# A graph network of four layers: the two node matrices built by frames of four edge tiles in order, relation rows made first in pairs, compared column numbers in a PSUM bank

## The chip, the cores and the metric

One core of a Trainium2 chip runs the whole program. The metric is the device time of one execution in microseconds (us), lower is better. The engines are PE (matmul), PEld (PE's weight load), DVE (VectorE), ACT (ScalarE), POOL (GpSimd) and SP (SyncE, which here only issues DMAs).

## What is computed

There are 3125 nodes of 64 features and 103125 edges (50000 drawn edges in both directions and one loop at each node), sorted by target node (`dst`). An edge has a source, one of 16 relation types and a weight.

```
x = ln(x + segment_sum(x[src] @ W0[etype], dst))
x = ln(x + concat(segment_sum(x[src], dst) / max(deg, 1), x) @ W1.T + b1)
x = ln(x + segment_sum(x[src] * w, dst))
y = feats(A x, A^2 x, A^3 x, A^4 x) @ fc.T + bias, where A v = segment_sum(v[src] * w, dst)
x = ln(x + prelu(y))
```

`feats` are absolute differences of the powers. Layer 0 needs, for each edge, a row of the table x @ W0[r] (one of 16 x 3125 rows). All later layers use two matrices, one of edge counts and one of edge weights, by source and target node.

## The kernel before

Nodes are cut into CH = 25 chunks of PC = 125. The edges are cut into 806 tiles of 128 in their sorted order, an edge on each partition.

**Preparation.** SP loads x, the relation weights (L408), then the edge arrays (L411 to L415) and small weights (to L424). DVE computes for each edge the row number in the relation table, the source's place in its chunk (`lo`), and the key dst * 25 + source chunk (L669 to L679), each laid out with 128 edges of a tile along the free axis. PE turns these arrays (L1015) so that a tile's edges lie along the partitions, and ACT copies them out (L554). Then PE makes the relation table, chunk by chunk (L1047: two f32 matmuls of 64 x 512 a chunk), ACT copies a chunk out (L561) and issues its store to DRAM on its own queue (L563). DVE meanwhile works out, by comparing the tiles' ranges with the windows, where each window's edges begin, and how many do not fit (L681 to L747).

**The loop.** For the matrices, the columns (targets) are cut into 325 windows of 9 or 10 nodes, 13 for each of the 25 steps (a step is a block of 125 targets). A window handles TPW = 4 tiles beginning with the first that has one of its edges, so a tile that lies across two windows is handled twice: 1300 tile products of each matrix. For a window DVE makes the one-hot matrix of `lo` (L853, four tiles at once, two SBUF operands), compares the key with 252 column numbers (L856, bf16, one instruction a tile) and casts the one-hot (L859). ACT scales the comparison by the edge weight (L587), stages the next window's edge data (L573, at an offset that it loads into a register at L396) and copies a finished window from PSUM into `stage` (L579). PE multiplies: f32 one-hot by scaled keys (L1103) for the weights, bf16 by bf16 (L1105) for the counts. After each step SP waits for the last window and stores `stage` to both matrices in DRAM, with two DMAs of 1562.5 KB in pieces of 2500 B (L441), waits until they have landed (L443), and lets the half go free.

Beside this, layer 0: POOL issues an indirect DMA for each of the 806 tiles (L535), which gathers its 128 rows of the relation table. Blocks of NT = 30 tiles alternate between two halves of `gathered`. POOL waits for PE to be done with a half before it fills it again. DVE makes a one-hot of the target within the block (L791, L795), PE sums the block (L1068), DVE copies the sum (L811), makes two shift matrices (L805, L806), PE places the sum over two chunks of nodes (L1073), and DVE adds it to `acc` (L819). The 27 blocks are two more than the steps, so the last two have no windows beside them.

At the end of each step DVE, PE and SP branch over code for edges that don't fit; it isn't run for this data. Two steps are one turn of a hardware loop.

**After the loop** DVE makes the degrees (L931) and the first layer norm, PE turns x and multiplies (L999, L1156), and SP streams the matrices back from DRAM (L459) for six products (L1170). Each instruction queue runs in order; what is written as a wait holds up all that stands behind it on its engine.

Of the kernel before, what the change touches and what calls it, by code (L numbers as in the profile page):

```python
# [11 lines left out]
P = 128  # L29
# [4 lines left out]
EPS = 1e-5  # L34

# [3 lines left out]
assert CH * PC == N and N * DIV_MUL < 1 << 24 and all(n * DIV_MUL >> DIV_SHIFT == n // PC for n in range(N))  # L39
# [7 lines left out]
WIN = 10  # L47
WC = WIN * CH
WS = WC + 2
TPW = 4  # L50
NT = 30
BLOCKS = -(-TILES // NT)
BLOCK_TILES = [min(NT, TILES - NT * b) for b in range(BLOCKS)]
STEPS = CH
WPS = -(-PC // WIN)
NARROW = WPS * WIN - PC
START = [WIN * j - min(j, NARROW) for j in range(WPS + 1)]
WINS = STEPS * WPS
BLK = PC
XT = 8  # L60
RC = 3 * P

SLOTS = 4
SLOT = [j % 3 for j in range(WPS - 1)] + [3]

DB = WPS - 2


def parts_of(n):
    return [(n * k // DB, n * (k + 1) // DB) for k in range(DB)]  # L70


assert WPS % 3 == 1 and WINS <= RC and TILES + XT + TPW < TP and STEPS % 2 == 1 and NT * BLOCKS <= TP
assert STEPS < BLOCKS == STEPS + 2

YB = 4
GB = 3
GROUPS = -(-STEPS // GB)
GN = GB * BLK
LASTB = STEPS - (GROUPS - 1) * GB  # L80
COLS = STEPS * BLK
# [12 lines left out]
D1 = F + 1  # L94


def build(nc, x_in, src_in, dst_in, type_in, weight_in, rel_w, l1_w, l1_b, fc_w, fc_b, prelu_a, out):
    with ExitStack() as ctx:
# [39 lines left out]
        PREP = 75400  # L138
        prep, loop = Part(body, 0, PREP), Part(body, PREP, body.size)

# [9 lines left out]
        NR = 6 + 2 * TG  # L150
        range_dram = nc.dram_tensor("ranges", (NR, P), F32, kind="Internal").ap()

# [6 lines left out]
        small = sb("small", [P, 2 * F + 1])  # L159

        src_i = prep.take([P, TG, P], I32)
        dst_i = prep.take([P, TG, P], I32)
        typ_i = prep.take([P, TG, P], I32)
        tmp_i = prep.take([P, TG, P], I32)
        tmp2_i = prep.take([P, TG, P], I32)
        src_f = prep.take([P, TG, P])
        hi_f = prep.take([P, TG, P])
        w_f = prep.take([P, TG, P])
        dst_f = prep.take([P, TG, P])
        lo_f = prep.take([P, TG, P])  # L170
        key_f = prep.take([P, TG, P])
        gid_f = prep.take([P, TG, P])
        scr_f = prep.take([P, TG, P])
        scr2_f = prep.take([P, TG, P])
        has_a = prep.tensor[:, 0:TG * RC].rearrange("p (a b) -> p a b", b=RC)
        assert RC <= 3 * P
        has_start = prep.at
        has = prep.take([P, TG, RC])
# [1078 lines left out]
```

## Time and profile before

| | us |
|---|---|
| median of three runs (1767.05 to 1795.14) | 1767.64 |
| the profiled execution's own time | 1767.2 |
| its span in the profile | 1765.4 |

| engine | busy us | share of the span |
|---|---|---|
| PE | 1536.3 | 87% |
| DVE | 952.5 | 54% |
| ACT | 822.8 | 47% |
| POOL | 821.3 | 47% |

The profile is of one execution. Matmuls are pipelined and their ends are modelled, so the busy time of PE says little of its load. An engine's idle time is put down to what released it; "issue" is idle time in which the engine waited for nothing that the profile shows, such as loading a register, a branch or fetching code. An f32 matmul is shown as two instructions. POOL's 821.3 us leave out what lies between two gathers.

### The profile page before, as it was taken

How to read it: one execution, taken by the hardware profiler on the slowest of the kernel's cores; microseconds unless marked ns; L12 is line 12 of the kernel's file. 1: busy time of each engine (PE TensorE's matmuls, PEld its weight loads, DVE VectorE, ACT ScalarE, POOL GpSimd, SP SyncE). 2: the span in 40 equal slices, each digit the busy share in tenths (PEclk: the TensorE clock that was granted, in tenths of full speed). 3: DMA queues.
4: the chain of work that ended last, by engine and by line, in shares of the span. 5: the costliest groups of instructions: out<-in, count | busy, mean ns of one | idle time of the engine just before them, and what ended most of it. 6: DMA issues, size and time to landing. Idle time of an engine off the chain costs nothing.

```text
span 1765.4 us, 30632 instructions
## 1 busy us (share of the span) xinstructions
PE 1536.3 (87%) x9072; PEld 1136.0 (64%) x9073; DVE 952.5 (54%) x3061; ACT 822.8 (47%) x2086; POOL 821.3 (47%) x833
## 2 busy tenths in 40 slices
PE   4879999999999999999999996469879799999994
PEld 3368888888778788888777785343434445555454
DVE  5388888887788888887888883130010200000024
ACT  3567777777677777777777772010000100000002
POOL 2077777777777777777777777700000000000000
PEclk8989999999999999999999997569989899999996
DMA  3613433233334333333333333149999688887850
GB/s 87 276 26 130 140 98 99 98 99 99 98 116 146 106 98 99 99 99 99 123 134 110 99 98 100 26 189 421 396 420 372 238 313 320 307 326 286 338 210 19
DMA packets 103979, 307.03 MB, mean 174 GB/s; under 512 B 25553, under 2 KB 28857, under 8 KB 103833
## 3 DMA queue, kind: packets, MB, share of 16 engines
q1 hardware_dynamic: 74442, 266.11, 39.3%
q0 software_dynamic: 25792, 26.46, 6.4%
q10 hardware_dynamic: 3600, 13.11, 1.8%
q14 instruction: 126, 1.03, 0.2%
q8 instruction: 19, 0.31, 0.1%
HBM read 211.70 MB, written 93.92 MB: 173 GB/s over the span
## 4 chain that ended last, share of the span: by engine, by line
POOL 42%; PE 28%; issue 13%; DMA 10%; DVE 4%; ACT 1%; SPq 1%; DVEq 0%; PEld 0%; POOLq 0%; ACTq 0%
POOL body L535 42%; PE ps L1170 18%; DMA body<-weights_t 5%; DMA body<-counts_t 4%; PE ps L1103 3%; PE ps L1047 2%; PE ps L1181 2%; PE ps L1229 1%; PE ps L1068 1%; PE ps L1105 1%; DMA body<-rel_rows,body 0%; DVE body L919 0%; DVE body L927 0%; DVE ln_s L916 0%; PE ps L1015 0%
## 5 line engine op out<-in xcount | busy, mean ns | idle before, releaser
L535 POOL DMA_INDIRECT body<-rel_rows,body x806 | 811.1, 1006 | 321.8 <-issue 244.4
L1103 PE MATMUL ps<-body 128*128 128x250 f32 x2600 | 642.0, 391 | 53.8 <-ACT body L587 51.3
L587 ACT ACTIVATE body<-body 128x250 f32<-128x250 bf16 x1300 | 546.3, 494 | 45.7 <-DVE body L856 44.2
L1103 PEld LDWEIGHTS ps<-body 128*128 128x128 f32 x2600 | 481.0, 195 | 109.4 <-ACT body L587 44.3
L1170 PE MATMUL ps<-body 128*64 128x375 f32 (+1 forms) x2700 | 456.8, 469 | 45.3 <-DVE body L927 23.5
L1170 PEld LDWEIGHTS ps<-body 128*64 128x64 f32 x2700 | 214.0, 138 | 284.0 <-issue 178.8
L856 DVE TENSOR_SCALAR body<-body 128x252 bf16<-128x252 bf16 x1300 | 368.7, 363 | 0.0
L579 ACT COPY body<-ps 128x500 f32<-128x500 f32 (+1 forms) x325 | 191.1, 588 | 210.6 <-PE ps L1105 210.1
L1068 PE MATMUL ps<-body 128*128 128x65 f32 x1612 | 229.2, 278 | 68.9 <-DMA body<-rel_rows,body 66.8
L1068 PEld LDWEIGHTS ps<-body 128*128 128x128 f32 x1612 | 213.9, 200 | 82.4 <-issue 69.8
L607 ACT COPY y_t<-ps 128x375 f32<-128x375 f32 (+2 forms) x54 | 24.2, 449 | 481.2 <-PE ps L1170 481.2
L853 DVE TENSOR_TENSOR body<-body 128x512 f32<-128x512 f32 x325 | 222.6, 685 | 8.5 <-PE ps L1105 6.7
L1105 PE MATMUL ps<-body 128*128 128x250 bf16 x1300 | 197.0, 274 | 0.0
L795 DVE TENSOR_SCALAR body<-body 128x128 f32<-128x128 f32 x806 | 184.9, 287 | 1.0 <-DVE body L791 1.0
L969 DVE COPY body<-ps 128x1024 f32<-128x1024 f32 x4 | 4.9, 1225 | 311.8 <-PE ps L1170 311.8
L1105 PEld LDWEIGHTS ps<-body 128*128 128x128 bf16 x1300 | 128.9, 99 | 55.0 <-issue 4.0
L859 DVE CAST body<-body 128x512 bf16<-128x512 f32 x325 | 138.8, 427 | 0.0
L811 DVE COPY body<-ps 128x65 f32<-128x65 f32 x27 | 6.1, 227 | 104.4 <-PE ps L1068 104.4
L573 ACT COPY body<-body 128x12 f32 x325 | 60.9, 187 | 0.0
L617 ACT ACTIVATE body<-body 128x768 f32<-128x768 f32 (+1 forms) x8 | 7.0, 870 | 104.5 <-DVE body L919 104.2
L946 DVE TENSOR_TENSOR x<-ps,rdeg 128x1600 f32<-128x1600 f32 x1 | 1.8, 1825 | 98.7 <-PE ps L1181 98.7
L952 DVE TENSOR_TENSOR x<-ps,body 128x1600 f32<-128x1600 f32 x1 | 1.8, 1825 | 89.7 <-PE ps L1181 89.7
(156 smaller groups left out, 486.4 us busy)
## 6 DMA issues: line engine op xcount, KB each, us to landing
body<-weights_t SPq DMA_DIRECT2D x140, 937.5 KB, 8.2
weights_t<-body SPq DMA_DIRECT2D x24, 1562.5 KB
counts_t<-body SPq DMA_DIRECT2D x24, 1562.5 KB
body<-counts_t SPq DMA_DIRECT2D x40, 937.5 KB, 9.1
body<-rel_rows,body POOLq DMA_INDIRECT x806, 2.4
rel_rows<-body ACTq DMA_DIRECT2D x25, 512.0 KB, 2.6
body<-weights_t_last SPq DMA_DIRECT2D x25, 312.5 KB, 4.8
weights_t_last<-body SPq DMA_DIRECT2D x1, 1562.5 KB
```

The source lines that it names most:

```text
L535: pool.indirect_dma_start(out=gathered[:, b % 2, s, 0:F], out_offset=None, in_=y_dram[:, :], in_offset=bass.IndirectOffsetOnAxis(ap=e_gid[ ...
L573: act.copy(e_stage[:, slot, :].rearrange("p (t k) -> p t k", k=3), e_all[:, bass.ds(lo, TPW), :]).then_inc(staged, 1)
L579: act.copy(stage[:, turn, :, :, START[j]:START[j + 1]].rearrange("p m c d -> p (m c) d"), ps[:, SLOT[j], 0:2 * WC].rearrange("p (m d c) -> ...
L587: last = act.activation(key_w[:, SLOT[j], s, :], key_b[:, SLOT[j], s, 0:WC], ACT.Copy, scale=e_stage[:, j, 3 * s + 2:3 * s + 3])
L795: last = v.tensor_scalar(dsel[:, s, :], iota_f[:, :], dst_stage[:, s:s + 1], None, ALU.is_equal)
L853: v.tensor_tensor(sel_f[:, SLOT[j], :, :], iota_f[:, :].unsqueeze(1).to_broadcast([P, TPW, P]), e_stage[:, j, 0:3 * TPW:3].unsqueeze(2).to ...
L856: last = v.tensor_scalar(key_b[:, SLOT[j], s, :], iota_b[:, 0:WS], base, e_stage[:, j, 3 * s + 1:3 * s + 2], ALU.add, ALU.is_equal)
L859: v.tensor_copy(sel_b[:, SLOT[j], :, :], sel_f[:, SLOT[j], :, :]).then_inc(selb_ready, 1)
L1068: last = pe.matmul(ps[:, 6, 0:D1], dsel[:, s, :], gathered[:, half, s, :], start=(s == 0), stop=(s == n - 1))
L1103: pe.matmul(ps[:, SLOT[j], 0:WC], sel_f[:, SLOT[j], s, :], key_w[:, SLOT[j], s, :], start=(s == 0), stop=(s == TPW - 1))
L1105: last = pe.matmul(ps[:, SLOT[j], WC:2 * WC], sel_b[:, SLOT[j], s, :], key_b[:, SLOT[j], s, 0:WC], start=(s == 0), stop=(s == TPW - 1))
L1170: last = pe.matmul(o, x[:, c, :], m[:, 0:blocks, ci, :], start=(c < 2), stop=(c >= CH - 2))
```

## The change

The loop goes over frames in place of windows. A frame is G = 4 tiles in their order, 202 in all, so each tile is handled once. The frame covers 20 target nodes beginning with the first target of its first tile (500 PSUM columns for each matrix), and the four tiles get fixed ranges in it: nodes 0 to 6, 2 to 10, 6 to 15, 9 to 19. PE first zeroes both banks with a product of zero rows, then adds each tile's product at its columns. As the first node can have edges in the frame before, its column is added by DVE (`first_node`), and ACT copies the other 19 nodes of both matrices into `stage`, which is now a ring of two blocks, twice, since a frame can lie over the ring's end. DVE and ACT each load two table entries per frame into registers for the places in the ring. Whether the data fit the frames is checked by DVE between the loop and the last block, and a slow path repeats the work if not.

Seven frames are a block of 28 tiles for layer 0, with 29 blocks. Two blocks are one turn of the loop. Before the loop, relation rows are made two chunks at a time from partitions 0 to 63 and 64 to 127, three of the copies are DVE's, the stores move from ACT's queue to SP's, and the edge arrays are turned in between; loads are shared between SP's and ACT's queues.

```diff
-WIN = 10
-TPW = 4
-NT = 30
+G = 4
+FW = 20
+SUB = [(0, 7), (2, 11), (6, 16), (9, 20)]
+FC = FW * CH
+KF = 7
+NT = KF * G
+YB = 6
+YS = [(0, 1), (2, 3), (6, 7)]
+Y_DVE = (1, 3, 5)
...
 SP:
+            for c in range(CH):
+                wait_y_copied(sp, c)
+                sp.dma_start(y_dram...[c], y_rows[:, c % YB, :]).then_inc(y_stored[c % YB], 16)
+            def store(i, at, done):
+                for m, to in enumerate((weights_t, counts_t)):
+                    for cg in range(CG):
+                        sp.dma_start(block_view(to, i)[cg], stage[:, m, CI * cg:CI * cg + CI, at:at + BLK]).then_inc(done, 16)
+            for i in range(CH):
+                frames = sp.value_load(tab_end[0:1, i:i + 1], min_val=2, max_val=NF + 2)
+                sp.wait_ge(evicted, frames)
+                sp.wait_ge(added, frames)
+                store(i, FW + BLK * (i % 2), blk_stored)
+                sp.wait_ge(blk_stored, STORE * i + STORE)
+                sp.sem_inc(blk_free, 1)
...
 POOL:
+            for b in range(NB):
+                for k in range(frames_of(b)):
+                    if b >= 2:
+                        pool.wait_ge(rel_done, KF * (b - 2) + k + 3)
+                    for s in range(tiles_of(b, k)):
+                        pool.indirect_dma_start(...)
...
 ACT:
+            def put_out(f, b, q, q2):
+                act.wait_ge(added, f + 3)
+                act.wait_ge(evicted, f + 2)
+                frame = ps[:, 2 * b:2 * b + 2, 0:FC].rearrange("p m (d c) -> p m c d", c=CH)[:, :, :, 1:FW]
+                act.copy(stage[:, :, :, bass.ds(q + 1, FW - 1)], frame)
+                act.copy(stage[:, :, :, bass.ds(q2 + 1, FW - 1)], frame).then_inc(evicted, 1)
+            def step(i, half, frames):
+                for k in range(frames):
+                    q, q2 = frame_tables(f - 1)
+                    act.wait_ge(key_ready, f + 1)
+                    for s in range(G):
+                        last = act.activation(key_w[:, b, KO[s]:KO[s] + KW[s]], key_b[...], ACT.Copy, scale=e_stage[:, half, G * k + s, 2:3])
+                    last.then_inc(keyw_ready, 1)
+                    if k == 3 and frames == KF:
+                        stage_block(i + 1, 1 - half)
+                    put_out(f - 1, 1 - b, q, q2)
...
 DVE:
+            v.tensor_copy(ps[:, 5, 0:FC], iota_f[:, 0:FC]).then_inc(iota_put, 1)
+            iota = ps[:, 5, 0:FC]
+            def first_node(f, b, q, need):
+                v.wait_ge(blk_free, need)
+                v.wait_ge(win_done, f + 3)
+                v.wait_ge(evicted, f + 2)
+                a = stage[:, :, :, bass.ds(q, 1)].rearrange("p m c o -> p m (c o)")
+                v.tensor_tensor(a, a, ps[:, 2 * b:2 * b + 2, 0:CH], ALU.add).then_inc(added, 1)
+            def step(i, half, frames):
+                for k in range(frames):
+                    q = range_of(v, tab_q, f, FW + RING - 1)
+                    need = range_of(v, tab_need, f, CH + 2, 1)
+                    if k == 3:
+                        c0 = range_of(v, tab_c0, i, CH - 1)
+                    v.wait_ge(win_done, f + 1)
+                    for s in range(G):
+                        last = v.tensor_scalar(sel_f[:, b, s, :], iota[:, 0:P], e_stage[...0:1], None, ALU.is_equal)
+                    for s in range(G):
+                        last = v.tensor_scalar(key_b[...KW[s]], iota[:, CH * SUB[s][0]:CH * SUB[s][1]], e_stage[...1:2], None, ALU.is_equal)
+                    v.tensor_copy(sel_b[:, b, :, :], sel_f[:, b, :, :]).then_inc(sel_ready, 1)
+                    first_node(f - 1, 1 - b, q, need)
+                    v.wait_ge(rel_done, f + 1)
+                    for s in range(G):
+                        last = v.tensor_scalar(dsel[:, b, s, :], iota[:, 0:P], e_stage[...3:4], None, ALU.is_equal)
+                    if k == 1:
+                        block_out(i - 1, 1 - half, i)
+                    if k == 3:
+                        block_add(i - 1, c0)
+            with v.Fori(0, LOOPS) as it:
+                step(2 * it, 0, KF)
+                step(2 * it + 1, 1, KF)
+            (16 linked subtract and reduce over 202, some 20 small ones, four over 806: tab_flag)
+            step(NB - 1, 0, LAST_F)
...
 PE:
+            def y_pair(q):
+                for hh in range(2):
+                    for k, c in enumerate(chunks):
+                        last = pe.matmul(ps[:, YS[c % 3][hh], :], xt[F * k:F * k + F, q, :], rel_sb[F * k:F * k + F, 8 * hh:8 * hh + 8, :]...)
+            (y_pair 0 to 5, edges 0 and 1, y_pair 6 to 8, edges 2 to 9, y_pair 9 and 10, bounds, y_pair 11 and 12)
+            def frame_sums(f, b, tiles):
+                pe.wait_ge(evicted, f + 1)
+                pe.wait_ge(added, f + 1)
+                zero(2 * b, FC)
+                zero(2 * b + 1, FC)
+                pe.wait_ge(sel_ready, f + 1)
+                pe.wait_ge(keyw_ready, f + 1)
+                for m, (sel, key) in enumerate(((sel_f, key_w), (sel_b, key_b))):
+                    for s in range(tiles):
+                        last = pe.matmul(ps[:, 2 * b + m, CH * SUB[s][0]:CH * SUB[s][1]], sel[:, b, s, :], key[...], start=False, ...)
+            def frame_rows(i, half, k, f, b, landed_, tiles, last_one):
+                pe.wait_ge(dsel_ready, f + 2)
+                pe.wait_ge(rows_landed[half][k], landed_)
+                for s in range(tiles):
+                    last = pe.matmul(ps[:, 6 + half, 0:D1], dsel[:, b, s, :], gathered[:, half, G * k + s, :], ...)
```

The lines in brackets put several lines of the diff into words.

## Rows read from the trace of the kernel before

**Rows 1.** The page, the chain that ended last, by engine and by line.
```profile
POOL 42%; PE 28%; issue 13%; DMA 10%; DVE 4%; ACT 1%; SPq 1%; DVEq 0%; PEld 0%; POOLq 0%; ACTq 0%
```
**Rows 2.** The gathers of L535: min/median/max ns, then what ended their idle time.
```profile
L535 POOL DMA_INDIRECT body<-rel_rows,body x806: 940/946/1657, 87.6 to 1143.1; - x162
...
  issue: 244.4, 802
```
**Rows 3.** Engines in a stretch of the loop, and L535 in loop and quiet stretch.
```profile
200.00:400.00 200.00, 186.05 (x1132) 161.08 (x1132) 168.12 (x578) 151.06 (x401) 153.59 (x153) 0.98 0.33 106
...
L535 POOL DMA_INDIRECT body<-rel_rows,body x648 | 653.6, 1009 | 197.5 <-issue 197.2 <-PE ps L1068 0.3
...
L535 POOL DMA_INDIRECT body<-rel_rows,body x33 | 31.2, 946 | 10.1 <-issue 10.1
```
**Rows 4.** Timeline (start us, us, what) of POOL, then DVE, about 213 us.
```profile
213.46 1.42 POOL L535 DMA_INDIRECT body<-rel_rows,body  x1 [0.30 <-issue]
...
213.39 0.67 DVE L853 TENSOR_TENSOR body<-body 128x512 f32<-128x512 f32 x1
```
**Rows 5.** Timeline and groups of the start, 0 to 92 us.
```profile
11.23 5.50 PE L999 MATMUL ps<-ident,x 128*64 128x128 f32 x25 [11.23 <-POOL body L523]
...
53.49 29.45 PE L1047 MATMUL ps<-rel_sb,body 64*128 64x512 f32 x68
...
L561 ACT COPY body<-ps 128x1024 f32<-128x1024 f32 x25 | 25.3, 1012 | 21.6 <-PE ps L1047 21.6
```
**Rows 6.** Timeline of DVE: instructions back to back from SBUF (two) and PSUM.
```profile
32.01 2.39 DVE L689 TENSOR_SCALAR body<-body 128x384 f32<-128x384 f32 x7
...
202.92 0.67 DVE L795 TENSOR_SCALAR body<-body 128x128 f32<-128x128 f32 x3
...
1174.08 2.02 DVE L940 TENSOR_TENSOR body<-ps,body 128x512 f32<-128x512 f32 x4 [15.25 <-PE ps L1156]
```
**Rows 7.** Timeline of DVE: register loads and steps' ends; DMA share beside the loads.
```profile
86.35 0.17 DVE L758 COPY body<-body 128x12 f32 x1 [1.18 <-issue]
...
87.86 0.17 DVE L758 COPY body<-body 128x12 f32 x1 [0.58 <-issue]
...
208.71 0.24 DVE L791 TENSOR_SCALAR body<-body 128x30 f32 x1 [5.11 <-issue]
...
243.35 0.24 DVE L791 TENSOR_SCALAR body<-body 128x30 f32 x1 [1.58 <-issue]
...
84.00:87.00 3.00, 0.00 (x0) 0.00 (x0) 0.35 (x2) 0.00 (x0) 0.00 (x0) 0.56 0.57 231
87.00:90.00 3.00, 0.00 (x0) 0.00 (x0) 0.69 (x4) 0.00 (x0) 2.06 (x2) 0.50 0.04 11
```
**Rows 8.** SP's wait for block stores; DMA queue 1 in 0:90 and 211:221.
```profile
SPq L443 <- DMA counts_t<-body: 212.3, 21, 10.8
...
q1 hardware_dynamic: 8248, 2.90, 16.0%
...
q1 hardware_dynamic: 1312, 3.20, 85.3%
```
**Rows 9.** Groups of PE and ACT, and ACT's timeline at 215 us.
```profile
L1103 PE MATMUL ps<-body 128*128 128x250 f32 x2600 | 642.0, 391 | 53.8 <-ACT body L587 51.3
...
L1068 PE MATMUL ps<-body 128*128 128x65 f32 x1612 | 229.2, 278 | 68.9 <-DMA body<-rel_rows,body 66.8
...
L1105 PE MATMUL ps<-body 128*128 128x250 bf16 x1300 | 197.0, 274 | 0.0
...
214.92 0.55 ACT L579 COPY body<-ps 128x450 f32<-128x450 f32 x1
215.36 1.68 ACT L587 ACTIVATE body<-body 128x250 f32<-128x250 bf16 x4
```
**Rows 10.** Timeline after the last gather: DVE's degrees, SP's first loads of counts.
```profile
1149.80 0.18 DVE L931 TENSOR_SCALAR deg<-body 128x25 f32<-128x25 f32 x1
...
1170.23 42.88 SPq L459 DMA_DIRECT2D body<-counts_t  x21
```

More of the change, by code:

```diff
@@ L38 @@
 DIV_MUL, DIV_SHIFT = 4195, 19
-assert CH * PC == N and N * DIV_MUL < 1 << 24 and all(n * DIV_MUL >> DIV_SHIFT == n // PC for n in range(N))
+assert CH * PC == N and N * DIV_MUL < 1 << 24 and all(n * DIV_MUL >> DIV_SHIFT == n // PC for n in range(N + 20))
 TILES = -(-E // P)
@@ new lines, in build @@
+        tab_flag = body.take([1, 1], I32)
+        f_lo, f_n, f_cum, f_zero = [body.take([1, CH]) for _ in range(4)]
+        build_end = body.at
+        body.at = stage_end
+        x_sel_f = body.take([P, P])
+        x_sel_b = body.take([P, P], BF16)
+        x_key_b = body.take([P, XC], BF16)
+        x_key_w = body.take([P, XC])
+        x_dsel = body.take([P, P])
+        x_rows = body.take([P, D1])
+        x_idx = body.take([P, 1], I32)
+        assert body.at <= stage_end + 4 * YB * RELS * F
@@ L1022, in _ @@
+            pe.transpose(ps[0:F, 5, F:2 * F], l1_rows[:, 2, :], ident[0:F, 0:F])
             for j in range(3):
[L1023 to L1036 removed]
@@ new lines, in step @@
+            def step(i, half, use, frames, tail):
+                for k in range(frames):
+                    f = KF * i + k
+                    b = (KF * half + k) % 2
+                    tiles = tiles_of(NB - 1, k) if tail else G
+                    frame_sums(f, b, tiles)
+                    if k == 2:
+                        block_turn(i - 1)
+                    frame_rows(i, half, k, f, b, 16 * G * use + 16 * tiles, tiles, k == frames - 1)
+            with pe.Fori(0, LOOPS) as it:
+                step(2 * it, 0, it, KF, False)
+                step(2 * it + 1, 1, it, KF, False)
@@ new lines, in _ @@
+            step(NB - 1, 0, LOOPS, LAST_F, True)
+            pe.wait_ge(xcols_ready, 1)
+            pe.wait_ge(rel_out, NB + 1)
+            for k in range(2):
+                last = pe.matmul(ps[0:1, 7, P * k:P * k + P], counts[:, 1 + k:2 + k], ident[:, :], start=True, stop=True)
+            last.then_inc(xcols_put, 1)
+            block_turn(NB - 1)
+            pe.sem_inc(pe_through, 1)
+            pe.wait_ge(flag_ready, 1)
+            flag = pe.value_load(tab_flag[0:1, 0:1], min_val=0, max_val=TILES)
```

1162 lines of the change are left out of this document (571 added, 591 removed).

## The prediction

> **What bounds the kernel now.** I read the chain that ended last first: 42% of the span is POOL at L535, the gathers of relation rows, and "issue" (time in which an engine waited for nothing shown) is 13% [rows 1]. Then the gathers themselves: 806, from 87.6 to 1143.1 us, never waiting on data worth naming (0.9 us on PE); the 244.4 us of idle time are the 0.30 us between two of them [rows 2]. So one POOL queue sets 1055.5 us, a pitch of 1.31 us for each tile of 128 edges. Everything else in the loop has room: DVE is busy 168 and ACT 151 of 200 us, PE 186 [rows 3]. POOL's pitch isn't constant. In 150 to 1000 us a gather takes 1009 ns, in the quiet stretch 1100 to 1140 us 946 ns [rows 3], and the long ones (1.42 us) stand where DVE runs one SBUF instruction behind the other [rows 4]. Before the loop there is an 87.6 us start, in which relation rows are made by 50 matmuls of 0.87 us each, two to a chunk, at 1.72 us a chunk [rows 5]. After the last gather DVE starts the degrees (L931) at 1149.8, and the rest of the kernel, 615.6 us, is products bound by DMA and PE, which the change doesn't touch.
>
> **What the change does to POOL.** The same 806 gathers. DVE's broadcast comparison of two SBUF operands (L853) goes, and 12 of 13 DVE instructions of a frame read their column numbers from PSUM. I take a pitch between that of the quiet stretch, 0.946 + 0.30 = 1.25, and 1.31; 1.25 is nearest. 806 x 1.25 = 1007 us, 48 less.
>
> The Trainium skill (SBUF — State Buffer, Who interferes with whom) says that a DVE instruction with one SBUF input at most, outside the two-port modes, doesn't hold up GpSimd. Rows 3 and 4 agree as far as they go; by that rule POOL would have the 48 us. It counts only if POOL still ends last.
>
> **DVE per frame of four tiles, the term that decides.** Before, per four tiles DVE does one L853, four L856, one L859 and four L795. The pitch of instructions run back to back is what counts, not their duration. From SBUF with a column as scalar: seven of 384 columns in 2.39 us, 0.33 each, three of 128 in 0.67 (about 0.20), so 0.52 ns a column and 0.13 us fixed [rows 6]. From PSUM: four adds (three of 512, one of 64) in 2.02 us, 0.60 per 512, so 1.04 ns a column [rows 6]. An f32 source in PSUM thus takes twice the time a column, as two SBUF sources do (L853). A frame has now:
> 8 comparisons of 128 columns (L795's work and L853's, cut in four): 8 x (0.13 + 0.13) = 2.13, I take 2.16;
> 4 of 175, 225, 250 and 275 columns: 4 x 0.13 + 925 x 1.04 ns = 1.51;
> the cast of 512, 0.33 to the next; the add of the frame's first node, 50 columns, 0.19.
> That is 4.19 us. Block ends (a copy, two comparisons, an add) each seven frames: 0.10.
> Bounds: if PSUM ran like SBUF, 4.19 would be 3.2; if each of the 12 had 0.065 us more to start, 5.0. I take 4.19.
>
> The Trainium skill (VectorE: DVE Perf Modes, the TRN2 errata) gives 120 cycles plus one for each column for a source in PSUM, at 0.96 GHz. By it the twelve take 3.53 us for my 3.67, a frame is 0.14 shorter, and the total would be 28 us lower.
>
> **Register loads.** Each frame DVE loads two table entries (ring position, blocks needed) into registers, each seventh a third one. The row for it is L758: load, then a copy, 0.58 us idle before it [rows 7], 0.76 us from copy to copy, of which the load is some 0.65. Just before, at 86.35, it was 1.18 us, when the last row stores were in flight (DMA share 0.57, then 0.04) [rows 7]. In the loop before, single loads stand behind several instructions and cost nothing; bounds 0 and 1.5 us a frame. Two loads and the wait behind them need about 1.5 us, and what stands in DVE's queue ahead of them is the add and four comparisons, 1.27 us less what passes before the last is queued. I take 0.50 exposed, third load included.
> While a block store is in flight each load is 0.6 us longer. A store pair lands in 10.1 us now (212.3 / 21) [rows 8]. After it is ten DMAs in pieces of 500 B; small pieces cost 28 ns each (16.0% of 16 x 90 us over 8248), the 2500 B ones 104 ns (85.3% of 160 us over 1312) [rows 8]. 6400 x 28 / 16 = 11 us against 8.5, so about 13, up to 20. Of 44 us a block that is 0.3 to 0.45; times 2.14 loads x 0.6: 0.45 us a frame.
> The jump back costs 5.11 - 1.58 = 3.5 us [rows 7], once in 14 frames: 0.25.
> Sum: 4.19 + 0.10 + 0.50 + 0.45 + 0.25 = 5.49 us a frame, over POOL's 4 x 1.25 = 5.0 and even over 5.24 of before. DVE becomes the bound.
>
> **ACT and PE.** ACT: four scalings (1.68 us for four of 250 [rows 9], 1.6), two copies of 950 columns for one of 450 to 500 (0.55, so about 0.95 each), 3.6 us. PE: four f32 and four bf16 products of 231 columns on average (now 642.0 and 197.0 us over 325 windows, so 2.0 + 0.6 per 250; 1.83 + 0.56), two zeroing products 0.42, four row products 0.28 each (229.2 / 806) [rows 9]: 3.9 us. Both are under 5.49. The round DVE keys, ACT scaling, PE sums, DVE's add of the first node takes 2.6 + 1.6 + 2.4 us plus handovers, and with two buffers may take 7.9; it hides. Behind DVE's new wait for PE's sums stand the four comparisons for the rows and the next frame's, and PE and ACT wait for those. The doubled copy is free as long as DVE needs over 4 us.
>
> **The start.** Rows first, before the edge arrays: PE needs x and the relation weights, some 10.5 us (now it waits to 11.23 for POOL's constants [rows 5]). The arrays of targets and weights go to ACT's queue, the row stores to SP's behind the small weights, out of the queue by 22.2; copies of chunks wait for neither. Two chunks share PE's row halves; then copying (1.01 us a chunk) sets the pace [rows 5], and the stores hardly less. Nine pairs to 30, eight groups of edge transposes at 1.1 (0.25 each, and a copy between) to 39, two pairs to 43, two rounds of bounds to 48. The last pairs are queued behind these: rows are stored and the first gather starts at 55, 33 earlier. DVE then makes tables (about 2.0 + 3.3 + 3.0 us) and the PSUM bank, and the first frame starts at 60.5.
>
> **After.** Between the loop and the last block, DVE checks whether the frames hold everything: 16 linked pieces of 0.38, 20 of 0.2, four over 806 columns, in all 15 us, at which DVE is alone. With the last frame: sums, counts, nine linked pieces, block end, flag and branch: 9 us to the degrees (now 5.7 from the last gather's end). The last store lands well within the 20.4 us between L931 and the first load of counts (1149.8 to 1170.2) [rows 10].
> Sum: 60.5 + 202 x 5.49 + 15 + 9 = 1193.5 against 1149.8, +43.7. The profiled execution took 1767.2 us over a span of 1765.4, and the median shown is 1767.64, so they are the same: 1767 + 44 = 1811 us.
>
> **The rivals.**
> A, faster, POOL keeps the bound: DVE needs 4.9 us a frame or less, because its loads are hidden. For: in the loop of now ACT loads a register each window, and its L587 follow with no idle time [rows 9]. Against: that is a single load with over 1.5 us of work ahead of it. First gather 55, 784 tiles to 1035, the 15 us of checks, six frames of 4.8, 9 us: 1094, -56, so 1711. It decides below 4.95; each 0.1 us a frame is 20 us.
> B, slower: PSUM is dearer to start (5.0 for 4.19) or loads stay long: 6.2 us a frame, 1955 at the worst, 1890 at 5.9.
> C: the row halves of PE don't run together. 1.72 a chunk remain, 25 x 1.72 + transposes 10 + bounds: the first frame 13 us later, 1824. No row of before shows such a pair.
> D: what the change says isn't done, the frames don't hold all edges and the slow repeat runs: hundreds of us; the four ranges of columns are wide for 33 edges a node. 2%.
>
> **How the numbers follow.** Forecast, DVE bound at 5.1 to 5.9: 0.55; A or nearly: 0.22; B 0.12; C 0.09; D 0.02. 2% is about what a measurement of this kernel can tell from no change: 1732 to 1803, or 5.10 to 5.45 us a frame. Of the forecast 0.22 lies within it, 0.31 above; of C 0.03 within; of A 0.22 below, and 0.02 of the forecast's edge. Faster 0.24, same 0.25, slower 0.51. The range runs from A to the edge of B: 1700 to 1890; the forecast's own is 1735 to 1890.
>
> **What would show it.** DVE busy over 80% in the loop, with idle time "issue" before the frame's first comparison (0.3 to 0.6 us, over 1 during a store); the comparisons' pitch 0.27 and 0.38; gathers at 945 to 960 ns, but waiting for PE row products, since the queue runs two blocks ahead; first gather near 55; a DVE stretch of 15 us before the last frames. Wrong if POOL waits for nothing, if PE or ACT is full, or if DVE's idle time names ACT or PE.

## The result and the profile after

The changed kernel takes 1832.69 us (median, 1830.55 to 1841.34) beside 1767.35 us for the kernel before: a ratio of 1.038, 95% interval 1.035 to 1.041. It is slower, by 65 us. The forecast was 1811, in a range of 1700 to 1890. The kernel before has executions in a slower state too, 1791 to 1817 us at a granted clock of 0.90 to 0.92 where the others have 0.93 to 0.94; every ratio compares executions of the faster state, taken in the same session.

The chain that ended last no longer names POOL. It went from 42% POOL at L535 [rows 1] to this (by engine, then the page's line for L1169 and others):

```profile
PE 42%; DVE 22%; DMA 12%; issue 11%; DVEq 7%; ACT 4%; ACTq 2%; SPq 1%; PEld 0%
PE ps L1169 18%; PE ps L1247 16%; DVE body L848 6%; DMA body<-weights_t 6%; DVEq L396 6%; DVE body L851 6%; DMA body<-counts_t 4%; DVE body L859 4%; ACT body L641 3%; PE ps L1258 2%; ACTq L396 2%; PE ps L1179 1%; PE ps L1081 1%; DMA x<-x 1%
```

DVEq at L396 is DVE's queue loading a table entry into a register: 6% of the chain, in a place where the kernel before had nothing. The gathers, L548 now, answer [rows 2]; the stretch of the loop answers [rows 3] (PE, PEld, DVE, ACT and POOL busy, granted clock, DMA share, GB/s):

```profile
L548 POOL DMA_INDIRECT body<-rel_rows,body x806: 938/944/1252, 80.0 to 1102.7; - x162
...
  issue: 238.6, 783
...
  PE ps L1179: 11.6, 22
```
```profile
200.00:400.00 200.00, 157.93 (x819) 123.38 (x818) 154.63 (x531) 124.40 (x224) 152.15 (x158) 0.82 0.63 94
```

POOL gathers at a pitch of 1.27 us a tile (1022.7 us over 805 steps; 1.31 before) and ends at 1103.7, 40 us earlier than before. The last frame of DVE starts only at 1176.2. POOL waits for PE only 11.6 us in all, and PE for no gather: at 4 x 1.27 = 5.08 us for four tiles POOL draws slowly ahead of frames that come every 5.36 us, and DVE still has its last frames to do when POOL is through. No engine is full: DVE 155 of 200 us, PE 158 at a lower clock, 0.82 for 0.98. So one has to look at what ends DVE's idle time (groups of DVE from 100 to 1100 us: busy, mean ns of one, idle time ahead of it and what ended it):

```profile
L851 DVE TENSOR_SCALAR body<-ps,body 128x175 bf16<-128x175 f32 x744 | 288.0, 451 | 0.0
L848 DVE TENSOR_SCALAR body<-ps,body 128x128 f32<-128x128 f32 x744 | 209.0, 344 | 135.8 <-issue 130.8 <-PE ps L1169 2.6
L859 DVE TENSOR_SCALAR body<-ps,body 128x128 f32<-128x128 f32 x744 | 207.7, 342 | 0.2
L855 DVE CAST body<-body 128x512 bf16<-128x512 f32 x186 | 81.1, 436 | 0.0
L820 DVE TENSOR_TENSOR body<-body,ps 128x50 f32 x186 | 45.3, 244 | 76.4 <-PE ps L1169 76.2
```

All idle time of the 186 frames stands in two places: ahead of a frame's first comparison (L848), 0.70 us a frame, where DVE waits for nothing but its own queue, and ahead of the add of the first node (L820), 0.41 us a frame, where it waits for PE's sums. One frame after the other looks like this (DVE's timeline, start and us, in brackets idle time):

```profile
526.62 1.12 DVE L848 TENSOR_SCALAR body<-ps,body 128x128 f32<-128x128 f32 x4
527.66 1.54 DVE L851 TENSOR_SCALAR body<-ps,body 128x175 bf16<-128x175 f32 x4
529.12 0.42 DVE L855 CAST body<-body 128x512 bf16<-128x512 f32 x1
530.25 0.25 DVE L820 TENSOR_TENSOR body<-body,ps 128x50 f32 x1 [0.71 <-PE ps L1169]
530.41 1.12 DVE L859 TENSOR_SCALAR body<-ps,body 128x128 f32<-128x128 f32 x4
531.85 1.13 DVE L848 TENSOR_SCALAR body<-ps,body 128x128 f32<-128x128 f32 x4 [0.32 <-issue]
...
549.99 1.13 DVE L848 TENSOR_SCALAR body<-ps,body 128x128 f32<-128x128 f32 x4 [8.25 <-issue]
...
554.02 1.12 DVE L848 TENSOR_SCALAR body<-ps,body 128x128 f32<-128x128 f32 x4
```

The frame from 549.99 to 554.02 has no idle time: 4.03 us is DVE's work. The frame from 526.62 to 531.85 has 0.71 us for PE and 0.32 for the two loads. The 8.25 us are a jump back of the loop: 6.45 us pass before DVE's queue does anything, the rest are the next frame's loads. PE beside it (its timeline):

```profile
534.96 0.59 PE L1142 MATMUL ps<-body 1*128 1x500 bf16 x2
536.25 2.21 PE L1169 MATMUL ps<-body 128*128 128x175 f32 x12 [0.70 <-ACT body L641]
...
542.02 4.20 PE L1169 MATMUL ps<-body 128*128 128x175 f32 x12 [2.20 <-ACT body L641]
...
554.39 4.18 PE L1169 MATMUL ps<-body 128*128 128x175 f32 x12 [5.63 <-ACT body L641]
```

The same twelve products take 2.21 us, or 4.2 us after PE has stood idle. The granted clock is the number after the five engines in these stretches of 5 us:

```profile
535.00:540.00 5.00, 4.12 (x25) 2.87 (x24) 3.34 (x12) 2.83 (x5) 3.78 (x5) 1.00 1.23 156
...
550.00:555.00 5.00, 0.61 (x2) 0.64 (x3) 5.00 (x18) 2.38 (x5) 3.78 (x5) 0.50 1.19 172
```

It is 1.00 (2.4 GHz) while PE is busy, and 0.50 (1.2 GHz) after the jump, in which PE had nothing to do; there the sums take 4.18 us. This is where DVE's waits come from: in 123 of 200 frames the twelve products take under 2.5 us from the first's start to the last's end, and DVE waits over 0.1 us for them in one frame; in the other 77 they take longer, and DVE waits in 70, 1.08 us on average over the 77.

The start and the end, whose rows answer [rows 5] and [rows 10] (PE's timeline; 2 us stretches of all engines; then DVE and SP's queue after the loop):

```profile
24.08 3.10 PE L1070 MATMUL ps<-ident,x 128*128 128x128 f32 x13 [24.08 <-DMA x<-x]
...
34.53 1.99 PE L1081 MATMUL ps<-rel_sb,body 64*128 64x512 f32 x8 [1.16 <-ACT body L598]
37.68 1.99 PE L1081 MATMUL ps<-rel_sb,body 64*128 64x512 f32 x8 [1.16 <-ACT body L598]
```
```profile
8.00:10.00 2.00, 0.00 (x0) 0.00 (x0) 0.00 (x0) 0.00 (x0) 0.00 (x0) 1.00 1.21 239
...
14.00:16.00 2.00, 0.00 (x0) 0.00 (x0) 0.00 (x0) 0.89 (x1) 0.00 (x0) 1.00 0.07 20
...
20.00:22.00 2.00, 0.00 (x0) 0.00 (x0) 0.00 (x0) 0.00 (x0) 0.00 (x0) 1.00 0.08 18
```
```profile
1185.16 4.20 SPq L443 DMA_DIRECT2D weights_t_last<-body  x5
1185.92 0.29 DVE L834 TENSOR_TENSOR body<-body,ps 125x130 f32 x1 [0.88 <-PE ps L1152]
1189.40 10.28 SPq L443 DMA_DIRECT2D counts_t_last<-body  x5
1211.10 0.18 DVE L991 TENSOR_SCALAR deg<-body 128x25 f32<-128x25 f32 x1 [24.88 <-SPq L458]
```

PE waits until 24.1 us for x, while the DMA engines carry 0.07 of their load, about one engine of sixteen. At the end DVE has the last block added at 1186 and stands until 1211 for SP, which reads the flag (L458) and says so only once the last block is stored.

### The profile page after: what moved, and what is told of

It reads as the page before. It is cut to its first block, busy times and chain, and to the rows that moved or that the text cites. A ratio compares the mean times of both kernels' runs of the same rounds, so it can differ in the third digit from the quotient of the medians.

```text
span 1828.8 us, 29041 instructions
## 1 busy us (share of the span) xinstructions
PE 1446.7 (79%) x8002; PEld 989.6 (54%) x8003; DVE 971.0 (53%) x3138; ACT 770.8 (42%) x1369; POOL 779.3 (43%) x830
## 4 chain that ended last, share of the span: by engine, by line
PE 42%; DVE 22%; DMA 12%; issue 11%; DVEq 7%; ACT 4%; ACTq 2%; SPq 1%; PEld 0%
PE ps L1169 18%; PE ps L1247 16%; DVE body L848 6%; DMA body<-weights_t 6%; DVEq L396 6%; DVE body L851 6%; DMA body<-counts_t 4%; DVE body L859 4%; ACT body L641 3%; PE ps L1258 2%; ACTq L396 2%; PE ps L1179 1%; PE ps L1081 1%; DMA x<-x 1%; DVE body L820 1%
## 5 line engine op out<-in xcount | busy, mean ns | idle before, releaser
L548 POOL DMA_INDIRECT body<-rel_rows,body x806 | 773.5, 960 | 304.7 <-issue 238.6
L1169 PE MATMUL ps<-body 128*128 128x175 f32 (+5 forms) x2418 | 571.8, 398 | 229.5 <-ACT body L641 229.4
L1169 PEld LDWEIGHTS ps<-body 128*128 128x128 f32 (+1 forms) x2418 | 427.5, 192 | 401.0 <-issue 343.7
L1247 PE MATMUL ps<-body 128*64 128x375 f32 (+1 forms) x2700 | 453.9, 464 | 46.2 <-DVE body L987 23.5
L641 ACT ACTIVATE body<-body 128x175 f32<-128x175 bf16 (+3 forms) x808 | 327.7, 476 | 383.1 <-DVE body L851 381.0
L851 DVE TENSOR_SCALAR body<-ps,body 128x175 bf16<-128x175 f32 (+3 forms) x808 | 312.8, 451 | 0.0
L848 DVE TENSOR_SCALAR body<-ps,body 128x128 f32<-128x128 f32 x808 | 227.0, 344 | 140.9 <-issue 135.8
L859 DVE TENSOR_SCALAR body<-ps,body 128x128 f32<-128x128 f32 x808 | 225.5, 342 | 0.2
L1179 PEld LDWEIGHTS ps<-body 128*128 128x128 f32 x1612 | 213.1, 204 | 4.4 <-issue 0.6
L628 ACT COPY body<-ps 128x950 f32 x203 | 195.5, 963 | 30.3 <-DVE body L820 29.4
L629 ACT COPY body<-ps 128x950 f32 x203 | 197.1, 971 | 0.0
L1142 PE MATMUL ps<-body 1*128 1x500 bf16 x407 | 122.5, 381 | 1.1 <-DVEq L808 1.1
L820 DVE TENSOR_TENSOR body<-body,ps 128x50 f32 x203 | 49.5, 244 | 86.6 <-PE ps L1169 84.3
L855 DVE CAST body<-body 128x512 bf16<-128x512 f32 x202 | 87.9, 435 | 0.0
```

Source lines behind the costliest of these rows:

```text
L548: pool.indirect_dma_start(out=gathered[:, b % 2, G * k + s, 0:F], out_offset=None, in_=y_dram[:, :], in_offset=bass.IndirectOffsetOnAxis(a ...
L628: act.copy(stage[:, :, :, bass.ds(q + 1, FW - 1)], frame)
L629: act.copy(stage[:, :, :, bass.ds(q2 + 1, FW - 1)], frame).then_inc(evicted, 1)
L641: last = act.activation(key_w[:, b, KO[s]:KO[s] + KW[s]], key_b[:, b, KO[s]:KO[s] + KW[s]], ACT.Copy, scale=e_stage[:, half, G * k + s, 2:3])
L848: last = v.tensor_scalar(sel_f[:, b, s, :], iota[:, 0:P], e_stage[:, half, G * k + s, 0:1], None, ALU.is_equal)
L851: last = v.tensor_scalar(key_b[:, b, KO[s]:KO[s] + KW[s]], iota[:, CH * SUB[s][0]:CH * SUB[s][1]], e_stage[:, half, G * k + s, 1:2], None, ...
```

## The experiments

Each is an edit of the changed kernel. Times are medians; ratios are to the kernel before.

**The cut of x.**
```
-            sp.dma_start(x0[0:96, :, :], x_view[0:96, :, :]).then_inc(x_loaded, 16)
             sp.wait_ge(x_zero, 1)
-            sp.dma_start(x0[96:PC, :, :], x_view[96:PC, :, :]).then_inc(x_loaded, 16)
+            sp.dma_start(x0[0:112, :, :], x_view[0:112, :, :]).then_inc(x_loaded, 16)
+            sp.dma_start(x0[112:PC, :, :], x_view[112:PC, :, :]).then_inc(x_loaded, 16)
```


> Edit: the nodes' features are loaded as rows 0 to 111 and 112 to 124 (both behind the zeroing) in place of 0 to 95 and 96 to 124. In the profile of after the second piece is in flight from 2.62 to 24 us, and from 12 to 22 us the mean share of the 16 DMA engines is 0.07, about one engine of sixteen. Theory: 29 rows, not a multiple of 16, go through one engine, 29 x 25 pieces at 28 ns = 20.3 us; 13 rows are 325 pieces, 9 us, so PE begins at about 12 us in place of 24.1, and all that follows comes 11 to 12 us earlier: 1821. Rival (the piece stands behind the other queue's loads of relation weights and edges): the same 24 us, and 1833.


1821.1 us; ratio 1.0255, interval 0.998 to 1.053, too wide to show 12 us. The profile shows them (the gathers' row):
```profile
L548 POOL DMA_INDIRECT body<-rel_rows,body x806: 938/944/1267, 69.5 to 1096.6; - x162
```
PE begins at 14.5 in place of 24.1, and the first gather at 69.5 in place of 80.0. My arithmetic for the 13 rows (325 pieces through one engine) is wrong: the semaphore of x rises 13 times for them, from 13.03 to 14.40 us, and only once for the 29 rows of the changed kernel, at 23.95. The Trainium skill (DMA: Bandwidth & Descriptors, Why a DMA increments its semaphore by 16 and not by 1) says that a DMA is given the largest number of engines up to 16 that divides the slowest dimension on both of its sides. By that 29 rows go through one engine and 13 rows through 13; both traces agree.

The rival holds in part. Queues in the changed kernel, in 12 to 18 us and then in 18 to 22 us (packets, MB, share of 16 engines; q1 is SP's, q10 ACT's):
```profile
q10 hardware_dynamic: 160, 0.08, 4.4%
q1 hardware_dynamic: 166, 0.04, 3.1%
...
q1 hardware_dynamic: 284, 0.07, 8.0%
```
Until 18 us ACT's loads of edge rows (18.5 KB pieces, 37 rows) run beside x, the two together on about one engine's share, and x gets 28 pieces a us; alone it gets 71. So a piece costs 14 ns and not 28, and the 20.3 us of the expectation came out by luck.

**The flag.** Ahead of the last block's store, in place of behind it:
```
+                if i == CH - 1:
+                    sp.wait_ge(flag_ready, 1)
+                    flag = sp.value_load(tab_flag[0:1, 0:1], min_val=0, max_val=TILES)
+                    sp.sem_inc(flag_read, 1)
                 store(i, FW + BLK * (i % 2), blk_stored)
```


> Edit: SP reads the flag ahead of issuing the last block's store instead of behind its landing. Theory: DVE's degrees no longer wait the 24.9 us that stand on SP's queue, and begin 24 us earlier; but the first load of counts needs the last block in memory, and that store lands where it did. Degrees, norm and the two sets of transposes take 20.4 us from degrees to the first load in the profile before, so they now lie beside the store: 20 to 24 us less, 1810. Rival (the store itself is what ends last, its ten DMAs land at 1210 and SP goes on from there in either case, and the loads of counts follow at once): between 15 and 20 less only where the loads no longer wait for the degrees. Rival (PE's or POOL's flag ends last): no change, 1833.


1816.07 us, ratio 1.027 (1.021 to 1.033), 17 us less. The degrees start 1.3 us after DVE stops waiting:
```profile
1200.25 0.29 DVE L835 TENSOR_TENSOR body<-body,ps 125x130 f32 x1 [0.88 <-PE ps L1153]
1201.85 0.18 DVE L992 TENSOR_SCALAR deg<-body 128x25 f32<-128x25 f32 x1 [1.31 <-issue]
...
1228.26 31.44 SPq L477 DMA_DIRECT2D body<-counts_t  x16
```
The 25 us of waiting are gone, but the first load of counts comes only 28 us after the start of the last store (1200.1), since it needs it landed; in the changed kernel it was 46.6 us (1185.16 to 1231.79). That is 18.5 us less in the traces, and the second answer of the expectation: 17 for 24.

**The loads.** DVE's loads of `q`, `need` and `c0` moved from ahead of the frame's first comparison to behind the key comparisons:
```
+                    q = range_of(v, tab_q, f, FW + RING - 1)
+                    need = range_of(v, tab_need, f, CH + 2, 1)
+                    if k == 3:
+                        c0 = range_of(v, tab_c0, i, CH - 1)
                     v.wait_ge(self_ready, f + 1)
```


> Edit: DVE's two or three register loads of a frame are placed behind the key comparisons instead of ahead of the first comparison, so that four queued comparisons cover them. Theory (exposed loads cost, as the prediction had it, but 0.3 us a frame by the profile of after: 140.7 us of idle time ahead of L848 less 80.8 in the 15 longest gaps): 60 us less of idle time ahead of L848. If DVE is the bound in every frame the time is 1833 - 60 = 1773. Rival (the round DVE keys, ACT, PE, first node sets the frame, with PE at its lower clock): the idle time moves to L820, which waits for PE's L1169, and the time falls by 0 to 20 us, 1813 to 1833.


1775.7 us, ratio 1.002 (0.996 to 1.008): 57 us less, all of the loss but 8 us, and by the interval not told apart from the kernel before. Groups of DVE, 100 to 1100 us (L844 is the L848 of the changed kernel), then the gathers' row and who waited for them:
```profile
L844 DVE TENSOR_SCALAR body<-ps,body 128x128 f32<-128x128 f32 x772 | 215.4, 340 | 58.9 <-issue 58.9
...
L820 DVE TENSOR_TENSOR body<-body,ps 128x50 f32 x194 | 46.8, 241 | 113.4 <-PE ps L1169 113.1
```
```profile
L548 POOL DMA_INDIRECT body<-rel_rows,body x806: 940/944/1278, 80.1 to 1105.1; - x162
...
  PE ps L1179: 4.0, 13
...
  PE ps L1179: 72.2, 32
```
Of 0.70 us a frame ahead of the first comparison 0.31 are left (58.9 over 193 frames, in 13 stretches, as often as the loop jumps). So here the jump can be read by itself. Two of the 13 (DVE), and the 2 us before the end of each (DMA share behind the granted clock):
```profile
230.46 1.12 DVE L844 TENSOR_SCALAR body<-ps,body 128x128 f32<-128x128 f32 x4 [8.03 <-issue]
...
297.85 1.12 DVE L844 TENSOR_SCALAR body<-ps,body 128x128 f32<-128x128 f32 x4 [1.86 <-issue]
...
228.50:230.50 2.00, 0.00 (x0) 0.00 (x0) 0.04 (x1) 0.00 (x0) 1.41 (x2) 0.90 1.20 165
295.80:297.80 2.00, 1.56 (x9) 1.45 (x9) 0.19 (x1) 2.00 (x3) 1.57 (x2) 1.00 0.16 36
```
Seven jumps take 1.9 to 2.1 us, at a DMA share of 0.10 to 0.18; the six under a block store take 7.0 to 8.0, at 0.63 to 1.23. The wait for PE's sums grew, from 0.41 to 0.58 us a frame, as the rival said, but the time fell by what the theory gave. And PE now waits 72 us for gathered rows, which it didn't in the changed kernel: POOL is back as the bound of the loop, 806 gathers at 1.27 us, hardly held up (4.0 us). POOL's pace thus caps what this edit can give: 57 us is the distance from DVE's chain to POOL, not the whole price of the loads.

**Loads twice.** The two loads made a second time, in their old place.


> Edit: DVE loads each frame's two table entries twice ahead of the first comparison. Theory (behind the queued 1.27 us a further load is exposed in full, 0.3 to 0.45 us): two more are 0.6 to 0.9 us a frame in the frames that don't wait for PE, less what they take from the waits for PE (0.42 us a frame): 202 x 0.4 to 0.8, so 1910 to 1995. Rival (loads are hidden behind PE's round): 1833 to 1850.


2018.41 us, ratio 1.1425 (1.136 to 1.149), 186 us more: 0.92 us a frame for two further loads, 0.46 each, above the range. Ahead of the first comparison (L850 here; groups of DVE, 100 to 1100 us) the idle time is 253.0 us over 158 frames, 1.60 a frame for 0.70, the whole 0.9:
```profile
L850 DVE TENSOR_SCALAR body<-ps,body 128x128 f32<-128x128 f32 x633 | 178.3, 344 | 265.2 <-issue 253.0 <-PE ps L1171 11.7
```
The single price was nearly right (0.3 to 0.45 expected), but I had let the wait for PE absorb half of it, and it absorbed next to nothing.

**PE filled.** `zero(2 * b + 1, FC)` made five times instead of once.


> Edit: PE repeats the second zeroing product of each frame four times more, while it would wait for the keys. Theory (the round): in the profile of after a frame's twelve products take 2.24 us at granted clock 1.00 and 4.2 us at 0.50, the frames alternate between 4.0 and 6.4 us, and the clock falls where PE has waited for ACT's L641; filled with work PE keeps the full clock, DVE's wait for L1169 (84 us over 70 frames) goes, and the time falls by 40 to 80 us, to 1755 to 1795, with a granted clock in the loop of 0.95 or more. Rival (the low clock costs nothing, DVE's own work and loads set the frame): four products of 0.29 us more on PE, no gain, 1833; and if PE has no room, up to 202 x 1.2 = 240 us more.


1818.2 us, ratio 1.030 (1.025 to 1.035), 14 us less, where 40 to 80 were expected. The stretch 100 to 1100 us, of the changed kernel and then of this one (PE first, the granted clock behind POOL):
```profile
100.00:1100.00 1000.00, 801.45 (x4200) 626.04 (x4200) 787.68 (x2709) 634.21 (x1144) 755.27 (x787) 0.84 0.65 98
```
```profile
100.00:1100.00 1000.00, 913.43 (x4981) 666.06 (x4981) 794.46 (x2727) 635.41 (x1152) 753.73 (x791) 0.89 0.66 99
```
112 us more work on PE, and the kernel isn't slower. The frames whose products take over 2.5 us fall from 77 to 39. But the waits for PE only move (groups of DVE in the same stretch, 187 frames):
```profile
L848 DVE TENSOR_SCALAR body<-ps,body 128x128 f32<-128x128 f32 x748 | 210.3, 344 | 146.0 <-issue 117.2 <-PE ps L1170 25.5
...
L820 DVE TENSOR_TENSOR body<-body,ps 128x50 f32 x188 | 45.6, 242 | 58.7 <-PE ps L1170 56.7 <-issue 1.8
```
They are 76.2 + 2.6 us in the changed kernel and 56.7 + 25.5 here, and of the 14.6 us between the two profiled executions 8 lie ahead of the degrees and 7 behind them, where the edit does nothing. So neither answer came, and what the low clock costs in all is left open.

**Column numbers from SBUF.** `iota = iota_f[:, 0:FC]` in place of the PSUM bank.


> Edit: the frame comparisons read the column numbers from SBUF, where they were before; nothing else. DVE's work in a frame falls by 8 x 0.06 + 4 x 0.11 = 0.9 us, to 3.1. Theory (DVE's chain of work and exposed loads sets the frame, 5.36 us now, and POOL stands close behind it at 4 x 1.27 = 5.08): the frame falls to what POOL allows, so 50 to 60 us less if gathers keep their 960 ns (1775); if the column numbers in SBUF make gathers longer, as the forecast had it, they go to 1000 ns or more, the pitch to 1.31, and the time is 1805 to 1810. Rival (the round through ACT and PE sets the frame): DVE's idle time ahead of L820 grows by what its work falls, and the time stays within 20 us of 1833.


1775.01 us, ratio 1.003 (1.000 to 1.006), 58 us less. DVE's frame is shorter by about the expected amount (647 us busy in 100 to 1080 us, for 806 where the loads were moved), and the time is what POOL's pace allows: the last gather starts at 1113.9. The 1805 for gathers of 1000 ns didn't come; here they take 980, for 960 with the bank. This edit and the moved loads shorten DVE's chain in quite different places and end within 1 us of each other, as POOL stops both.

**Three edits together**: the cut of x, the flag, the loads.


> Edit: the rows of x cut at 112, SP's flag read ahead of the last store, and DVE's loads behind the key comparisons, all three. Theory (three separate places: start, end, frame): 12 + 17 + 57 us less, 1833 - 86 = 1747, with POOL waiting for PE under 10 us in the loop and its 806 gathers at a pitch of 1.27, 1025 us. Rival (the last frames hang on something that the three share, as the landing of the last gathers behind a block store): 1760 or more.


1750.58 us, ratio 0.990 (0.986 to 0.993): faster than the kernel before, and 82 us less than the changed one, for 86 expected from the single edits. The gathers run from 69.7 to 1095.8, each 970 ns, and POOL waits 4.0 us for PE.

**The same with the column numbers from SBUF.**


> Edit: as the kernel with the three edits, and the column numbers read from SBUF. Here POOL's pitch sets the loop, so this shows what the PSUM bank does for POOL. Theory (reads from SBUF lengthen gathers): mean gather 1000 to 1010 ns in place of 969, 806 x 0.04 = 30 us more than the kernel with the three edits, 1777. Rival (one SBUF source doesn't hold POOL up, only the comparison with two did): the same 965 ns, and the same time or, by DVE's shorter frames, 5 us less, 1742 to 1747.


1773.38 us, ratio 1.002 (0.997 to 1.006), 23 us more than with the PSUM bank. Gathers with the bank (from the kernel with three edits), then without:
```profile
L549 POOL DMA_INDIRECT body<-rel_rows,body x806 | 781.9, 970 | 298.6 <-issue 241.4 <-DMA rel_rows<-body 53.3 <-PE ps L1180 4.0
```
```profile
L549 POOL DMA_INDIRECT body<-rel_rows,body x806 | 807.9, 1002 | 299.0 <-issue 241.4 <-DMA rel_rows<-body 53.6 <-PE ps L1180 4.0
```
The idle time is the same to 0.4 us, and the gathers themselves cost 26 us more. So the PSUM bank shortens POOL's gathers as forecast, and it is worth something only once POOL is the bound; while DVE is the bound the same bank costs 58 us. Why the gathers lose 32 ns here and only 20 in the changed kernel is left open.

**The checks ahead of the loop**, first in the changed kernel, then with the three edits.


> Edit: DVE's checks of the frames are made ahead of the loop instead of between the loop and the last block; nothing else. Theory (in the changed kernel DVE's chain sets the loop from its first frame to its last, so 15 us of DVE cost 15 us wherever they stand, less the few that POOL's and PE's slack takes back): 1825 to 1833. Rival (POOL's 1024 us of gathers, which don't wait for frames in the first 56 tiles, set the end): 15 us less, 1818.


1822.01 us, ratio 1.029 (1.016 to 1.042). The interval holds both answers; this run tells nothing.


> Edit: the kernel with the three edits, and the checks ahead of the loop. Here frames need 4.2 to 4.4 us and POOL's pitch of 1.27 us a tile sets the loop; POOL's first two blocks, 71 us of gathers, don't wait for a frame. Theory: the 15 us are hidden behind these gathers and no longer stand between the last gathers and the end, 1750.6 - 15 = 1736. Rival (the frames never make up for the later start, as PE's clock and the jump of the loop leave them no slack): 1750.


1739.65 us, ratio 0.987 (0.980 to 0.993), 11 us less than with three edits; the intervals overlap, but the degrees start at 1111.1 in place of 1124.1. The first frame starts 16 us later (89.5 for 73.5), and still the end comes 13 us earlier: the checks are hidden beside POOL's first two blocks, in the main.

**The last store on two queues**, added to the four.
```
+            for cg in range(CG):
+                act.dma_start(counts_t[1]...[(CH - 1) % GB][cg], stage[:, 1, CI * cg:CI * cg + CI, ...]).then_inc(blk_stored, 16)
```


> Edit: the kernel with the four edits, and of the last block's store the five pieces of counts issued by ACT beside the five of weights on SP. In the kernel with three edits the ten take 15.5 us to issue and the first load of counts starts 28 us after them, 7 us later than the 20.4 us of the work from the degrees to it. Theory (issuing ends last): 5 to 7 us less than the kernel with four edits, 1730. Rival (the DMA engines are the limit, share 1.2 in that stretch already): no difference.


1737.27 us, ratio 0.983 (0.977 to 0.989): not told apart from 1739.65. From the start of the last store to the first load of counts it is 27.3 us (1114.45, where ACT issues its first piece, to 1141.72), for 28.0 (1109.34 to 1137.31) with four edits. The issuing isn't what ends last; that the DMA engines are the limit is likely but not shown.

**Stores twice.**
```
-                store(i, FW + BLK * (i % 2), blk_stored)
-                sp.wait_ge(blk_stored, STORE * i + STORE)
+                for again in range(2 if i < CH - 1 else 1):
+                    store(i, FW + BLK * (i % 2), blk_stored)
+                    sp.wait_ge(blk_stored, STORE * (2 * i + again + 1))
```


> Edit: SP stores every block but the last a second time, once the first time has landed. Theory (a store in flight makes DVE's register loads and the loop's jump longer: idle of 0.3 and 3.7 us without, 1.0 and 8 us with one): with twice the time under a store, the loads cost 0.25 to 0.4 us a frame more and more of the 14 jumps are long, 50 to 110 us in all, 1885 to 1945; the DMA share in the loop rises from 0.66 by some 0.35. Rival (the long loads have nothing to do with stores): 1833 to 1840.


2078.47 us, ratio 1.177 (1.163 to 1.192), 246 us more and far above both. The groups of DVE, 100 to 1100 us:
```profile
L849 DVE TENSOR_SCALAR body<-ps,body 128x128 f32<-128x128 f32 x604 | 169.7, 343 | 144.0 <-issue 140.9 <-PE ps L1170 2.5
...
L821 DVE TENSOR_TENSOR body<-body,ps 128x50 f32 x151 | 36.9, 244 | 201.0 <-SPq L456 141.8 <-PE ps L1170 59.1
```
Ahead of the first comparison it is 0.93 us a frame for 0.70, so 0.23 x 202 = 46 us, near the 50 of the expectation. The rest is a wait that I hadn't priced: two stores take longer than the 44 us of a block, and DVE waits for a free place in the ring (141.8 us in these 1000, 200.5 us in the whole trace). 46 and 200 make 246 of 246.

## Why the prediction was right, and where it was wrong

The mechanism held in the main: DVE's chain of work and exposed register loads took the bound from POOL and the kernel got slower. That is shown by runs: moving the loads alone gave back 57 of 65 us and brought POOL's bound back, and so did 0.8 us less of DVE's work a frame. But one step was wrong, several sizes were off, and they cancelled by luck. One sign that it named for being wrong came: DVE's idle time names PE in 76.2 of 212 us. Two that it named for being right came short: DVE is busy 79% and not over 80, and POOL waits for PE's row products 11.6 us in all. In the order of its steps:

- **POOL.** Pitch 1.27 for 1.25, gathers 960 ns for 946. The step in kind was right, and the experiment with and without the bank gives its price, 26 us. The Trainium skill's rule (SBUF — State Buffer, Who interferes with whom), on which the prediction leaned for comparisons with one SBUF input, excepts the two-port modes, which such comparisons can enter. The prediction named the exception and didn't ask whether it applies. The trace agrees with it as far as it goes: from SBUF a column takes half the time that it takes from PSUM [rows 6], and beside such comparisons the gathers took 1002 ns for 970. Which mode DVE was in no run here shows.
- **DVE's work**: 4.03 us for 4.19. L848's group of four takes 1.03 us to the next start, 0.26 each, as worked out; the price of a column in PSUM carried over. The four key comparisons take 1.46 us; the prediction's own terms give 1.48, not the 1.51 that it wrote.
- **Register loads**: 0.50 exposed and 0.45 under stores were forecast, 0.95 together. Moving them took 0.39 of the 0.70 us ahead of the first comparison. The term is too large by more than half. It was charged to every frame, but many have none: the one from 549.99 to 554.02 is followed by the next without idle time. Ahead of the first comparison, jumps left out, stand 0.06 us of idle time where neither the frame before waited for PE nor a store was in flight (54 frames), 0.43 after a wait for PE (33), 0.38 under a store (65) and 0.67 with both (30). So the loads show mostly where DVE's queue has just been held up by PE, a tie between two terms that the prediction took as separate. One that isn't covered costs 0.46 us (the doubled loads), less than the 0.65 taken.
- **A block's store**: about 13, up to 20 us, forecast from piece sizes. Measured 25 (the last: 1185.16, when SP issues it, to 1210.4, when it goes on; the others 23.5 to 26.3), of which issuing the ten takes 14.5. A store is thus in flight 0.57 of the time, where 0.3 to 0.45 was priced.
- **The loop's jump**: 3.5 us forecast. With the loads moved it is 1.9 to 2.1 us without a store in flight and 7.0 to 8.0 with one, 0.31 us a frame on average (0.25 forecast).
- **The round DVE, ACT, PE, DVE, which "hides"**: wrong, this is the step that failed in the loop. DVE waits for PE 0.41 us a frame. The arithmetic took PE's products at full clock (2.4 us); after an idle stretch they take 4.2, and with two buffers that isn't hidden. The prediction never asked what the granted clock would be when PE has less to do: it went from 0.97 to 0.84 in the loop. That DVE waits where the products are slow is read from the trace (70 of 77 frames, against 1 of 123); what the clock costs in time filling PE didn't show.
- **The start**: 60.5 us for the first frame, measured 85.5. Of the 25 us, 13.6 are x, which arrives at 24.1 instead of 10.5, because of a cut at row 96; nothing in the prediction looked at how a DMA is cut. The other 11.4 are the making of rows, at 3.15 us a pair of chunks, where I had taken the copies' pace of 1.01 us a chunk: the first nine pairs take 31.2 us (24.1 to 55.3) for 19.5, and the rest of the start comes out nearly even. Rival C is nevertheless false: the four products of a pair take 1.99 us, where one chunk took 1.72 [rows 5]. The pair waits 1.16 us for ACT's copy each time, since the second pair needs banks that the first just left.
- **The end**: 9 us from the last frame to the degrees were forecast, "the last store lands well within the 20.4 us". It was read past a wait: DVE stands behind SP's flag, and SP behind its store. Measured 1180.3 (four us after the last frame's start) to 1211.1, 30.8. Fixing the flag gave 17 back, the rest is the store's own 25 us, longer than the 20.4.

The sum: the start +25.0, 201 frames at 5.34 for 5.49 (-29) and the last at 4.1 (-1.4), the checks 16.3 for 15 (+1.3), the end +21.8, and 2.1 behind the degrees, makes +20, which is 1831 for 1811; the profiled execution took 1830.6. So the total was near by luck: a loop priced 30 us too dear stood against a start and an end priced 47 us too cheap.

Rival A, POOL keeps the bound, didn't come for the change as it stands, but it is what one gets with the loads covered. It was priced at 1711 (its terms add up to 1088 us and not 1094, so to 1705); with the start and the end put right and the checks hidden the runs reach 1740, since the first gather comes at 70 instead of 55 and the pitch is 1.27.

## What to carry to other kernels

A register load belongs where several instructions are queued ahead of it, not at the head of a step that ends in short ones: the same two loads moved down eight comparisons were worth 57 us, as far as the next bound let them count. When a bound moves from one queue to a round over four engines, price the round with PE at its lower clock, since the idle time that the round brings is what lowers it. Look at the number of rows of every DMA that a start waits for, and at every semaphore that a finishing engine waits for on one that still has to store.

## What the runs showed of the hardware

- A load of 29 rows signals its landing once, one of 13 rows 13 times. The 29 rows kept about one DMA engine of sixteen busy from 12 to 22 us (share 0.07 to 0.08, 18 to 20 GB/s), until 18 us together with another queue's load of 37 rows; the same data cut at 112 ended 10 us earlier.
- A register load on DVE that nothing covers costs 0.46 us, averaged over the frames with and without a store in flight.
- Column numbers from SBUF lengthen POOL's gathers, 1002 ns for 970 and 980 for 960, although each DVE instruction has only one such input; and from PSUM they cost DVE 0.26 us for 128 columns where SBUF takes 0.20 [rows 6].
- The jump back of a loop of 14 frames took DVE 1.9 to 2.1 us with no block store in flight and 7.0 to 8.0 with one.
- Twelve products take 2.2 us at a granted clock of 1.00 and 4.2 at 0.50; the clock fell where PE had stood idle.
